# Decay-table products in three rounded steps, repeated blocks fetched along another route, and the first slot reordered

**Trace summary.** How to read it: one execution, slowest core, us unless ns; L and a number is a source line. 1 busy time by engine, 2 the same in 40 slices (tenths; PEclk the granted TensorE clock), 3 DMA queues, 4 the chain that set the end, 5 groups by cost and what they waited for, 6 DMA issues and landing times.

```text
span 1389.3 us, 19545 instructions
## 1 busy us (share of the span) xinstructions
PE 1345.3 (97%) x7836; PEld 971.2 (70%) x7836; DVE 1019.6 (73%) x1499; ACT 511.2 (37%) x804; POOL 379.0 (27%) x295
## 2 busy tenths in 40 slices
PE   4799999999999999999999999999999999999998
PEld 2657768677686767768577686767868677686766
DVE  7987777786777777777786777767777786677565
ACT  3225234242523425244242433425234252433412
POOL 3614123041420504123031322304123041330202
PEclk9899999999999999999999999999999999999999
DMA  7373451826438172461715626074451825426061
GB/s 261 121 194 118 121 171 63 208 84 163 141 89 222 38 215 81 126 210 58 209 44 152 190 76 197 31 192 150 114 160 68 210 94 143 161 72 172 25 158 61
DMA packets 91483, 186.21 MB, mean 134 GB/s; under 512 B 9858, under 2 KB 14594, under 8 KB 87298
## 3 DMA queue, kind: packets, MB, share of 16 engines
q1 hardware_dynamic: 91394, 184.98, 45.9%
HBM read 134.61 MB, written 50.33 MB: 133 GB/s over the span
## 4 chain that ended last, share of the span: by engine, by line
PE 57%; DMA 12%; DVE 11%; issue 8%; ACT 3%; SPq 2%; POOL 2%; DVEq 0%; POOLq 0%
PE ring L919 40%; DMA g_blocks<-g_f 7%; PE Tp L1093 5%; DMA grep<-g_blocks 5%; DVE U L825 4%; PE ring L912 3%; PE Tp L1102 3%; SPq L331 2%; PE ring L1114 2%; PE Tp L919 1%; DVE x L755 1%; DVE V L760 1%; ACT U L500 1%; DVE g_f L834 1%; PE ring L939 1%
## 5 line engine op out<-in xcount | busy, mean ns | idle before, releaser
L825 DVE TENSOR_TENSOR U<-grep,w_qs 128x1024 f32<-128x1024 f32 x256 | 300.8, 1220 | 74.4 <-DMA grep<-g_blocks 35.7
L385 POOL TENSOR_TENSOR x<-grep,b_row 128x512 f32<-128x512 f32 x64 | 80.7, 1293 | 572.8 <-DMA grep<-in_x 572.8
L1093 PE MATMUL Tp<-U,Arep 128*32 128x256 f32 x2048 | 145.9, 386 | 6.3 <-DVE U L825 6.1
L506 ACT ACTIVATE g_f<-g_f 128x512 f32<-128x512 f32 x64 | 40.4, 632 | 270.4 <-DVE g_f L830 270.2
L399 POOL TENSOR_TENSOR grep<-grep,beta_row 128x512 f32<-128x512 f32 x64 | 80.9, 1296 | 162.1 <-DMA grep<-x_tiles 162.1
L1093 PEld LDWEIGHTS Tp<-U,Arep 128*32 128x32 f32 x2048 | 54.1, 109 | 91.9 <-issue 55.2
L919 PE MATMUL ring<-x1T_hi,Wsoma_hi 128*128 128x512 f32 x256 | 114.7, 448 | 0.0
L830 DVE TENSOR_TENSOR g_f<-ring,bg_row 128x512 f32<-128x512 f32 x64 | 44.1, 689 | 85.8 <-PE ring L919 85.7
L919 PE MATMUL ring<-seq_hi,Wtemp_hi 128*128 128x512 f32 x256 | 106.8, 417 | 0.1
L919 PE MATMUL ring<-Wg_hi,seq_hi 128*128 128x512 f32 x256 | 100.4, 392 | 6.4 <-DVE seq_lo L691 6.4
L919 PE MATMUL ring<-Wg_hi,x1T_hi 128*128 128x512 f32 x256 | 104.2, 407 | 0.0
(11 more groups left out here) (158 smaller groups left out, 2762.0 us busy)
## 6 DMA issues: line engine op xcount, KB each, us to landing
grep<-g_blocks SPq DMA_DIRECT2D x256, 256.0 KB, 4.3
grep<-in_xc SPq DMA_DIRECT2D x16, 1024.0 KB, 6.4
grep<-in_x SPq DMA_DIRECT2D x16, 1024.0 KB, 8.7
x_tiles<-x SPq DMA_DIRECT2D x16, 1024.0 KB, 7.6
g_blocks<-g_f SPq DMA_DIRECT2D x64, 256.0 KB, 4.0
grep<-x_tiles SPq DMA_DIRECT2D x16, 1024.0 KB, 4.8
out<-U SPq DMA_DIRECT2D x64, 256.0 KB, 2.0
gamma_row<-in_g SPq DMA_DIRECT2D x9, 256.0 KB, 7.2
```

The source lines that it names most:

```text
L385: nc.gpsimd.tensor_tensor(new[:, b, :], x_t[:, b, :], b2_row[:, :], ALU.add).then_inc(xb2_ready, 1)
L506: nc.scalar.activation(g[:, b, :], g[:, b, :], ACT.Sigmoid).then_inc(sig_ready, 1)
L825: V_.tensor_tensor(U[:, (n + 2) % 4, :, :], grep[b % 2][:, :, at], w_qs[:, hh, at].unsqueeze(1).to_broadcast([P, NI, HC]), ALU.mult).then_ ...
L1093: last = nc.tensor.matmul(Tp[b % 2][i * L:(i + 1) * L, at], Arep[:, b * NI + i, hh, :], U[:, (n + 2) % 4, i, :], start=(hh == 0 and c == 0 ...
```

**Old kernel.**

| what | value |
|---|---|
| median of 3 runs | 1395.28 us (1391.39 to 1396.88) |
| the profiled execution | 1391.26 us, span 1389.3 us |
| TensorE busy | 1345.3 us, 97% |
| VectorE busy | 1019.6 us, 73% |
| ScalarE busy | 511.2 us, 37% |
| GpSimd busy | 379.0 us, 27% |
| granted TensorE clock | 0.992 |

**Reference program.**

```python
ctx = causal_ema(x, tau_ctx)                       # h = alpha * h + x over time
wg = sigmoid(concat([x, ctx]) @ Wg.T + bg)
gated = x * wg
h1 = gelu(x @ Wn1.T + bn1)
mod = 0.5 + sigmoid(h1 @ Wn2.T + bn2)              # 8 numbers per token
traces = [causal_ema(gated * mod[..., d:d+1], tau[d]) for d in range(8)]
temporal = sum(traces[d] * softmax(blend)[d] for d in range(8))
gate = sigmoid(temporal @ Wtemp.T + btemp)
soma = gelu(x @ Wsoma.T + bsoma)
x = x + layernorm((soma * gate) @ Wout.T) * gamma + beta
```

**Modification.** The gated blocks are stored from ScalarE's queue, ahead of the next gate, and no longer from SyncE's. The fourth block is repeated into `x1` of the same tile, which is finished by then, and the next tile's `xT` is loaded earlier, into the buffer that this frees. The products with `Epow` and `Eend` become three fp32r products each: ScalarE rounds the high parts of the state `V`, VectorE makes the rests, once per tile. The first block's product with the state comes later in TensorE's order. Small, oddly sized tensors are allocated last. In slot 0 work of VectorE, ScalarE and GpSimd is reordered.

```diff
 def repeat_spans(b):
     sp.wait_ge(g_stored[b], 16 * upto(1, k, 0))
-    if b >= 2:
-        sp.wait_ge(U_ready, upto(PIECES, k, 4 * (b - 2) + 3))
+    if b == 2:
+        sp.wait_ge(U_ready, upto(PIECES, k, 3))
+    elif b == 3:
+        sp.wait_ge(g_ready, upto(4, k, b))
+        sp.wait_ge(x1_stored, 16 * upto(1, k, 0))
...
+def spans_of(tile, b):
+    return x1[tile & 1] if b == 3 else grep[b % 2]
...
+# ScalarE
+def store_spans(b):
+    act.wait_ge(g_ready, upto(4, k, b))
+    nc.scalar.dma_start(g_dram[b], g[:, b, :]).then_inc(g_stored[b], 16)
+def states_high():
+    rows = state_rows(k)
+    act.wait_ge(V_ready, upto(1, k, 0))
+    nc.scalar.activation(V_hi[rows, :], smp[rows, :], ACT.Identity).then_inc(Vhi_ready, 1)
...
+# VectorE; carry_low does the same for rows 96 to 127, in even slots
+def states_low():
+    rows = state_rows(k)
+    dve.wait_ge(Vhi_ready, upto(1, k, 0))
+    V_.tensor_tensor(V_lo[rows, :], smp[rows, :], V_hi[rows, :].bitcast(F), ALU.subtract).then_inc(Vlo_ready, 1)
...
 def from_before(b):
-    pe.wait_ge(V_ready, upto(1, k, 0))
-    nc.tensor.matmul(Tp[b % 2][:, :], Epow[:, odd * NB + b, :], V[odd][:, :],
-                     start=False, stop=True).then_inc(full["T"], 1)
+    pe.wait_ge(Vlo_ready, upto(1, k, 0))
+    for m, (a, c) in enumerate(((0, 0), (0, 1), (1, 0))):
+        last = nc.tensor.matmul(Tp[b % 2][:, :], Epow[a][rows, b, :], V[c][rows, :], start=False, stop=(m == 2))
+    last.then_inc(full["T"], 1)
 def tile_state():
-    nc.tensor.matmul(smp[96:128, :], Eend[:, 0:L], V[0][:, :], start=True, stop=True).then_inc(full["carry"], 1)
+    for m, (a, c) in enumerate(((0, 0), (0, 1), (1, 0))):
+        last = nc.tensor.matmul(smp[:, :], Eend[a][:, :], V[c][:, :], start=(m == 0), stop=(m == 2))
+    last.then_inc(full["carry"], 1)
...
     soma_ended(1)
-    from_before(0)
     within_spans(1, 0)
     soma_begun(2)
+    from_before(0)
     within_spans(1, 1)
...
 # GpSimd, slot 0
-    pool.wait_ge(split_hi, 4)
-    split_low(3)
+    pool.wait_ge(y_ready, upto(4, 1, NB - 1))
...
 # VectorE, slot 0, after the rest of the context is rounded
     context_low()
+    split(3)
...
-if has_next:
+if has_next and k != 0:
     for b in range(NB):
         input_centred(b)     # layer_input(b) in the same way; slot 0 does both after its first gates
...
-if k == -1:
-    split(0)
...
 if k == -1:
     hidden_low(1)
+    split(0)
-elif k == 0:
-    span_tables()
```

More of the change, by code:

```diff
@@ L66, in sem @@
             return ctx.enter_context(nc.semaphore(name))
+        Rpow = sb("Rpow", [P, NI, D])
+        Dpow = sb("Dpow", [P, NH, L])
         Wg_raw, Wg_lo = sb_two_ways("Wg", [P, 2 * NC, C])
@@ L98, in cond_resid_kernel @@
         w_jd = sb("w_jd", [P, C])
[L99 to L102, removed]
+        Epow_raw, Epow_lo = sb_two_ways("Epow", [P, NB, P])
+        Epow = [sb("Epow_hi", [P, NB, P], R), Epow_lo]
+        Eend_raw, Eend_lo = sb_two_ways("Eend", [P, P])
+        Eend = [sb("Eend_hi", [P, P], R), Eend_lo]
         grep = [sb(f"grep_{n}", [P, NI, C]) for n in range(2)]
@@ L121, in cond_resid_kernel @@
         m_rep = U[:, 3, NI - 1, 64:64 + NB * NI * NH].rearrange("p (x h) -> p x h", h=NH)
-        V = [sb(f"V_{n}", [P, C]) for n in range(2)]
+        spare0, V_hi = sb_two_ways("V_hi", [P, C])
+        spare1, V_lo = sb_two_ways("V_lo", [P, C])
+        V = [V_hi, V_lo]
         soma, soma_lo = sb_two_ways("soma", [P, NC, TOK])
-        stats0, stats1 = (V[0][:, at:at + 6 * NB].rearrange("p (b s) -> p b s", s=6)
-                          for at in (128, 160))
-        mv0, mv1 = (V[0][:, at:at + 2 * NB].rearrange("p (b s) -> p b s", s=2) for at in (192, 208))
+        stats = sb("stats", [P, 16 * NB])
+        columns = sb("columns", [P, 11])
+        col, alpha_ctx, b1_col = columns[:, 0:9], columns[:, 9:10], columns[:, 10:11]
+        Wn2 = sb("Wn2", [P, D])
+        bn2_row = sb("bn2_row", [P, D])
+        lang = sb("lang", [1, BATCHES], mybir.dt.int32)
+        stats0, stats1 = (stats[:, at:at + 6 * NB].rearrange("p (b s) -> p b s", s=6)
+                          for at in (0, 6 * NB))
+        mv0, mv1 = (stats[:, at:at + 2 * NB].rearrange("p (b s) -> p b s", s=2) for at in (12 * NB, 14 * NB))
         rows4 = sb("rows4", [P, 4, NB])
@@ L138, in cond_resid_kernel @@
         con = spare[:, 0:BITS]
-        alpha = V[0][:, 0:LEVELS * ALS].rearrange("p (n a) -> p n a", a=ALS)
-        alpha_1 = V[0][:, 128:128 + LEVELS * ALS].rearrange("p (n a) -> p n a", a=ALS)
-        Qpow, Tpow = V[0][:, 256:288], V[0][:, 288:320]
+        alpha = spare0[:, 0:LEVELS * ALS].rearrange("p (n a) -> p n a", a=ALS)
+        alpha_1 = spare0[:, 128:128 + LEVELS * ALS].rearrange("p (n a) -> p n a", a=ALS)
+        Qpow, Tpow = spare0[:, 256:288], spare0[:, 288:320]
         factors = g[:, :, :].rearrange("p n c -> p (n c)")[:, 0:5 * 4 * L].rearrange("p (n a t) -> p n a t", n=5, a=4)
[L143 to L146, removed]
+        factors_s = spare0[:, 320:320 + 5 * D].rearrange("p (n d) -> p n d", n=5)
+        factors_e = spare0[:, 384:389]
+        blend_c = spare1[:, 0:NC * D].rearrange("p (n d) -> p n d", d=D)
+        blend_s = spare1[:, 64:64 + NC]
         blend_x = ema.rearrange("p n t -> p (n t)")[:, 0:3 * NC * P].rearrange("p (a n c) -> p a n c", a=3, n=NC)
@@ L164, in cond_resid_kernel @@
         g_stored = [sem(f"g_stored{n}") for n in range(NB)]
-        grep_in = [sem(f"grep_in{n}") for n in range(2)]
+        grep_in = [sem(f"grep_in{n}") for n in range(3)]
         stored = sem("stored")
@@ L184, in cond_resid_kernel @@
         blend_ready = sem("blend_ready")
+        tablehi_ready, tablelo_ready = sem("tablehi_ready"), sem("tablelo_ready")
+        Vhi_ready, Vlo_ready, carrylo_ready = sem("Vhi_ready"), sem("Vlo_ready"), sem("carrylo_ready")
         tables_ready = sem("tables_ready")
@@ L198, in cond_resid_kernel, with state_rows, earlier_rows @@
         xb2_ready, xbeta_ready, x1b_ready = sem("xb2_ready"), sem("xbeta_ready"), sem("x1b_ready")
+        def state_rows(tile):
+            return slice(0, P - D if tile & 1 else P)
+        def earlier_rows(tile):
+            return slice(0, P if tile & 1 else P - D)
         def upto(per_tile, tile, j):
@@ L247, in free_bank, with spans_in @@
             return bank_of(name, tile, j)
+        def spans_of(tile, b):
+            return x1[tile & 1] if b == 3 else grep[b % 2]
+        def spans_in(tile, b):
+            return (grep_in[2], 64 * upto(1, tile, 0)) if b == 3 else (grep_in[b % 2], 64 * upto(2 - b % 2, tile, b // 2))
         def turned_bank(tile, n):
@@ L330, in repeat_spans @@
                     for q in range(NQ):
-                        sp.dma_start(grep[b % 2][q * L:(q + 1) * L, :, :],
-                                     g_dram[b].rearrange("(i s) c -> s i c", i=NI)).then_inc(grep_in[b % 2], 16)
+                        sp.dma_start(spans_of(k, b)[q * L:(q + 1) * L, :, :],
+                                     g_dram[b].rearrange("(i s) c -> s i c", i=NI)).then_inc(spans_in(k, b)[0], 16)
                 if has_prev:
@@ L337, in slot @@
                             load_language((k + 1) // 2)
+                        sp.wait_ge(U_ready, upto(PIECES, k - 1, PIECES // 2 - 1))
+                        load_xT(k + 1)
                         sp.wait_ge(U_ready, upto(PIECES, k - 1, 3 * PIECES // 4 - 1))
                         load_x(k + 1)
-                        sp.wait_ge(U_ready, upto(PIECES, k - 1, PIECES - 1))
-                        load_xT(k + 1)
                         sp.wait_ge(full["h"], upto(1, k + 1, 0))
                     else:
-                        sp.wait_ge(U_ready, upto(PIECES, k - 1, PIECES - 1))
+                        sp.wait_ge(U_ready, upto(PIECES, k - 1, PIECES // 2 - 1))
                     sp.dma_start(x1_back[:, :, :].rearrange("p b c -> p (b c)"), x1_dram[(k - 1) & 1]).then_inc(ld_back, 16)
@@ L376, in slot @@
                 new = x1[(k + 1) & 1]
+                if k == 1:
+                    pool.wait_ge(U_ready, upto(PIECES, 0, PIECES - 1))
+                    pool.wait_ge(split_hi, 6)
+                    split_low(5)
                 if has_next:
@@ L381, in slot @@
                     if has_prev:
-                        pool.wait_ge(g_ready, upto(4, k - 1, NB - 1))
+                        pool.wait_ge(U_ready, upto(PIECES, k - 1, PIECES - 1))
                         pool.wait_ge(x1_stored, 16 * upto(1, k - 1, 0))
@@ L512, in slot @@
                 if has_cur:
+                    if k == 0:
+                        split(4)
+                        split(5)
                     open_gate(0)
@@ L516, in slot @@
                     if k == 0:
-                        split(4)
-                        split(5)
+                        act.wait_ge(tables_ready, 1)
+                        nc.scalar.activation(Epow[0][:, :, :], Epow_raw[:, :, :], ACT.Identity).then_inc(tablehi_ready, 1)
```

(70 more changed lines are left out.)

12 lines of the change are left out of this document (removed).

**After the run.** Run time went down by 1.6%.

The changed kernel takes 1372.11 us in the median (1370.63 to 1373.95, 4 runs); the kernel before took 1394.42 us beside it. The ratio is 0.9844, with a 95% interval of 0.9821 to 0.9868: the changed kernel is faster by 1.6%. The profiled execution has a span of 1368.8 us, 20.5 us less than before.

A forecast was written before the change was run, and what follows sets the result against it. TensorE, busy 97% of the span, was taken to bound the kernel. Savings of 17 + 1 + 3 + 6 = 27 us, less about 2 for type changes, gave 25 us, so 1370 us, range 1360 to 1382.

The forecast's parts named there:

- three fp32r products save 0.27 us each, 17 us, plus 1 for the table of the tile's end, less 2 for switches: TensorE's decay-table products: 0.69 us for three fp32r against 0.96 float32, on 64 products; Eend's eight perhaps 1 us more.
- TensorE waits 6.1 us for its pieces, of which 3 may go: TensorE's waits for VectorE's pieces: perhaps 3 of about 6 us lost, as VectorE's data comes earlier despite its new operations.
- earlier stores and the fourth block's own buffer remove most of VectorE's 35.7 us: VectorE's pieces waiting for repeated blocks: most of 35.7 us should go, more than paying for the new rest operations.
- the first slot gives 6 us: First slot: some 5 of TensorE's 6.4 us wait for the context's low part, plus 1 or 2 for x1 and modulation.
- The way to the other side: State's path through ScalarE, then VectorE: TensorE waits about 1.5 us per tile, 24 in all, ending near 1400; slower 0.02.
- No term for the alignment of operands: fp32r products on TensorE: aligned and unaligned operands show the same 0.23 us, so alignment was given no gain.

The follow-up runs named there:

- the whole route undone: Changed kernel with gated blocks stored from SyncE again, fourth block into the second of two buffers, next tile's loads at old places; rounded products kept: 1382.93 us, ratio 0.9923.

**Why the prediction was right, and where its terms were off.**

The forecast was 1370 us (1360 to 1382) and the kernel takes 1372.1. The total and the direction are right. Of the three terms that made it up, each missed, and their errors cancelled: the products were put at 16 us net and gave about 9, the wait for pieces at 3 and gave 7 or more, the first slot at 6 and gave about 1. That the total came out within 2 us is luck.

**The main cause.** Two parts give most of the gain: the gated blocks' stores leave SyncE's queue, and the decay-table products take less time on TensorE. With both undone in the changed kernel, 15 tiles take 1248.8 us, nearly as in the kernel before (1249.9), and the time is 1389.7 us, 17.6 us more than the changed kernel's 1372.1. With the stores alone put back on SyncE it is 1382.8 us, with the float32 products alone 1376.3 us. Undone from the changed kernel, the queue costs 14.3 us in 15 tiles and the products 9.0. Added one after the other to the kernel before, the queue gives 7.2 us, the own buffer, the memory order and the other orders together 2.6, and the products then 9.0: these are the 18.8 us by which the 15 tiles became shorter. Each of these figures is from single executions. By the medians, which hold the start too, the same three steps are 7.7, 9.4 and 4.2 us, the first slot's new order being part of the middle one. So the size of each share is known only roughly, and that of the middle step least.

**Step "three fp32r products save 0.27 us each, 17 us, plus 1 for the table of the tile's end, less 2 for switches": right in kind, too large.** The kernel with float32 products put back needs 9.0 us more in 15 tiles, not 16. An fp32r product of 512 columns takes 0.23 us, but the first one behind a float32 matmul takes 0.34, so the three take 0.81 us (594.65 to 595.46 us in the trace) instead of 0.69. Against the 0.96 us of the float32 product that saves 0.15 us. Between two groups of float32 matmuls the three take 0.89 us, where the float32 product took 1.05, which saves 0.16. So the term that was mis-sized is the switch: it was put at 2 us for all, and costs 0.1 us at nearly every one of 64 products. The table of the tile's end gave what was forecast, about 1 us: from the transposes ahead of it to the state product behind it lay 2.42 us before (604.96 to 607.38) and 2.28 us in the changed kernel (597.91 to 600.19), in each of eight tiles.

**Step "TensorE waits 6.1 us for its pieces, of which 3 may go": the mechanism was right, the size was not.** Putting the stores back on SyncE costs 14.3 us in 15 tiles, and moving them alone in the kernel before gains 7.2 us. There were two errors. First, half of the wait was thought to stay, and the 6.1 us were read as the whole of the loss. Most of it could go (with the stores alone moved, 6.1 fell to 2.4 us), and the loss was larger: the modelled end of a matmul hides the start of each wait, so that for one pair of pieces the profile showed 0.75 us idle where the distance between starts had grown by 1.03 us. Second, a faster TensorE asks for its pieces sooner. With the new products and the old queue, TensorE waited 13.6 us visibly, over twice as long as before: with the old queue much of the gain of the products would have turned into waiting. The 15 tiles of four kernels say the same: rounding the products gave 3.4 us with the old queue (1248.8 to 1245.4) and 9.0 us with the new one (1240.1 to 1231.1). These are single executions, whose waits vary from tile to tile, and the medians, in which the start varies too, don't show it (6.9 us with the old queue, 4.2 with the new). That the two parts help each other is argued from the waits and not shown.

**Step "earlier stores and the fourth block's own buffer remove most of VectorE's 35.7 us": 16.7 us are left, and it is the stores that count.** With the own buffer kept and the stores back on SyncE the kernel is as slow (1382.8 us) as with the whole route undone (1382.9 us); moved alone in the kernel before, the stores took the 35.7 us down to 22.4. SyncE had waited for the third block's store and issued four loads before it could issue the fourth store, 1.6 us after the block was ready, and that store then needed 5.2 us until its loads began, against 4.1 us from ScalarE's queue (medians of 16 tiles: 1.4 us, and 5.3 against 3.8). What the buffer adds once the stores are moved stays open: a part of the 2.6 us of tiles, or of the 9.4 us of medians, that it shares with the orders. It wasn't tried alone.

**Step "the first slot gives 6 us": the gain came and was lost again.** TensorE had waited 6.4 us for four VectorE operations on the context's low part. They did fall from 9.48 us to 2.48, now that GpSimd no longer splits a weight beside them, and the wait is gone. The row of the changed kernel's VectorE timeline:

```profile
53.57 2.48 DVE L731 TENSOR_TENSOR seq_lo<-U,seq_hi 128x512 fp32r<-128x512 f32 x4
```

From the transposes of the first `x1` to the first mark 49.7 us pass, where 54.6 had, 4.9 us less. But the start as a whole became only about 1 us shorter, since these transposes slipped from 34.4 to 38.3 us. GpSimd's first addition began at 14.8 us instead of 15.9, in the middle of VectorE's last small table operations, and six of the nine that were left then took 1.2 to 1.4 us each instead of 0.15 to 0.29. TensorE's wait for what VectorE makes next grew from 3.2 to 7.4 us. Held until the tables were done, GpSimd let the transposes start at 32.9 us, and the kernel took 1365.9 us; of these 5.4 us, 3.9 are the earlier start of the twelve products behind that wait, and 1.5 that these products ran at a granted clock of 1.00 and not 0.61. Whether the addition collides depends on where VectorE is as two loads land: the changed kernel with float32 products, whose setup is the same, began its addition at 15.2 us with only three of the operations left, of which two were slow, and had its transposes at 33.7 us. The forecast did not look at the setup at all.

**The way to the other side did not come.** It was feared that the state's longer path, through ScalarE and back to VectorE, would keep TensorE waiting 1.5 us in each tile. The changed kernel's waits show none of TensorE for the state: the state's first product stands two groups later in TensorE's order, 4.1 us after the span products are done, where it stood 1.5 us after them.

**"No term for the alignment of operands" held.** Small tensors of odd size were moved behind the large ones in memory, and the forecast gave that nothing. fp32r products take 0.23 us in both traces, and with memory order changed but both main parts undone the tiles take as long as before to within 1.1 us. The order in memory was not undone by itself.

**What to carry to other kernels.**

When TensorE looks saturated, compare the distance between starts of the same group of matmuls across tiles: where it grows, the group is waiting, and the idle time that the profile shows can be less than what it loses (here 0.75 of 1.03 us). A queue that both waits for a store and issues the loads behind it delays the next store; here it paid to give the store that VectorE waits for to an engine whose queue held no loads. Whether that is worth more once TensorE is faster, as the waits suggest, is not shown. Count the switch of types once per group of products that stands between float32 ones, and look at what the setup's small operations run beside when a load comes a microsecond earlier.

**What the runs showed of the hardware that was not expected.**

- The first fp32r product behind a float32 matmul takes 0.34 us to the next start, the following ones 0.23 to 0.24.
- The fourth block's store took 3.8 us (median of 16 tiles) from its issue to the issue of the loads that wait for it from ScalarE's queue, and 5.3 to 5.4 us from SyncE's behind four loads of 256 KB.
- VectorE operations of 1 to 128 columns, 0.15 to 0.29 us long, take 1.21 to 1.41 us while GpSimd adds two tiles in SBUF: about the 1.3 us of one of GpSimd's own additions. Those of 8 columns that followed a slow one stayed at 0.15 us.
- Whether GpSimd's first addition meets VectorE's table operations is decided by less than a microsecond between the two engines, and moved the first mark by 4 to 5 us (88.0 us with six slow operations, 83.5 us with two, 82.9 us with none). A part of that came by the clock: twelve products took 4.1 us at a granted clock of 0.61 and 2.6 us at 1.00.
